# First attention of a two-layer decoder: GpSimd's share of the next tile's first product queued directly behind the second product, the key rope steps behind it

**Profile.** One profiled execution on the slowest core, in us unless ns is written; L12 is line 12 of the kernel. 1 busy time (PEld: TensorE's weight loads), 2 busy tenths in 40 slices (PEclk: granted clock), 3 DMA queues, 4 the chain that ended last, 5 costly groups with the idle time before them and its releaser, 6 DMA issues.

```text
span 1000.6 us, 14480 instructions
## 1 busy us (share of the span) xinstructions
PE 813.4 (81%) x4638; PEld 520.1 (52%) x4638; DVE 734.1 (73%) x1431; ACT 477.8 (48%) x833; POOL 278.1 (28%) x223
## 2 busy tenths in 40 slices
PE   5577877728999998999986961597999978996997
PEld 2455655414555555555553430464555555774576
DVE  3889889887988888888858478856888862343724
ACT  0121121236888887888832363036888832222340
POOL 2678768440555500000003185110000000000000
PEclk9799988977999999999997975699999989999899
DMA  8300101423111511111020002517111100002001
GB/s 297 114 11 32 42 1 42 158 105 111 36 35 35 174 61 30 35 35 35 25 85 0 1 0 84 168 46 253 60 56 57 40 1 22 1 1 85 1 1 43
DMA packets 48221, 60.55 MB, mean 61 GB/s; under 512 B 3558, under 2 KB 40646, under 8 KB 47656
## 3 DMA queue, kind: packets, MB, share of 16 engines
q1 hardware_dynamic: 46596, 58.31, 17.7%
q10 hardware_dynamic: 1572, 1.57, 0.5%
HBM read 39.94 MB, written 16.78 MB: 57 GB/s over the span
## 4 chain that ended last, share of the span: by engine, by line
PE 55%; DVE 19%; ACT 9%; issue 7%; POOL 5%; DMA 3%; SPq 1%; ACTq 0%; DVEq 0%; POOLq 0%
PE psum L545 38%; PE psum L735 14%; ACT R L1112 4%; ACT R L1001 2%; DVE small L1563 2%; DVE R L1371 2%; DVE R L250 2%; POOL R L242 2%; PE psum L757 2%; DVE R L242 1%; POOL R L250 1%; POOL work L1797 1%; SPq L407 1%; DMA R<-in_key_pad 1%; DVE R L1630 1%
## 5 line engine op out<-in xcount | busy, mean ns | idle before, releaser
L1112 ACT ACTIVATE R<-R,negm 128x1024 f32<-128x1024 f32 (+4 forms) x256 | 213.4, 852 | 30.5 <-DVE negm L1487 14.8
L735 PE MATMUL psum<-ident_s,R 128*128 128x128 f32 x1344 | 193.2, 277 | 26.1 <-ACT R L1001 15.0
L1001 ACT ACTIVATE R<-psum 128x512 f32<-128x512 f32 (+4 forms) x287 | 145.9, 513 | 138.8 <-PE psum L545 110.6
L735 PEld LDWEIGHTS psum<-ident_s,R 128*128 128x128 f32 x1344 | 157.8, 142 | 72.8 <-ACT R L1112 47.5
L545 PE MATMUL psum<-R 128*128 128x128 f32 (+4 forms) x736 | 125.8, 329 | 1.7 <-ACT R L1001 0.9
L1500 DVE COPY R<-psum 128x512 f32<-128x512 f32 (+1 forms) x192 | 123.0, 641 | 4.6 <-PE psum L735 4.5
L545 PE MATMUL psum<-qks 96*128 96x512 bf16 (+3 forms) x384 | 117.7, 363 | 5.9 <-DMA qks<-k_parts 3.6
L1886 POOL COPY vst<-R 128x64 f32 (+3 forms) x64 | 18.5, 292 | 346.3 <-PE psum L545 299.9
L545 PEld LDWEIGHTS psum<-R 128*128 128x128 f32 (+1 forms) x736 | 90.5, 157 | 33.4 <-issue 15.0
L545 PE MATMUL psum<-R,vst 128*32 128x512 f32 x768 | 102.1, 604 | 0.0
L1487 DVE CUSTOM_DVE_ANT_0 R<-psum,R 128x1024 f32<-128x1024 f32 x64 | 78.0, 1220 | 17.1 <-issue 11.5
(11 more groups left out here) (258 smaller groups left out, 1253.9 us busy)
## 6 DMA issues: line engine op xcount, KB each, us to landing
qks<-q_parts SPq DMA_DIRECT2D x64, 96.0 KB
qks<-k_parts SPq DMA_DIRECT2D x32, 192.0 KB
R<-in_ctxT SPq DMA_DIRECT2D x2, 2048.0 KB, 8.1
R<-in_W SPq DMA_DIRECT2D x2, 2048.0 KB, 11.0
q_parts<-R SPq DMA_DIRECT2D x8, 384.0 KB, 2.9
qks<-k_parts SPq DMA_DIRECT2D x32, 96.0 KB
R<-R SPq DMA_DIRECT2D x16, 128.0 KB, 2.0
R<-in_attn_mask SPq DMA_DIRECT2D x1, 2048.0 KB, 9.9
```

What stands on the lines that cost most here:

```text
L735: m = pe.transpose(ps[bank][:, k * P:k * P + P], prob_of(p, j)[:, (k0 + k) * P:(k0 + k) * P + P], ident[:])
L1001: return act.activation(o, i, ACT.Copy)
L1112: act.activation(prob_of(p, j)[:, 0:w], tneg[j % 4][:, 0:w], ACT.Exp, bias=negm[:, j % 4:j % 4 + 1], scale=-1.0).then_inc(sg("exped"), 1)
```

**Timings so far.**

- median of 3 runs: 1005.09 us (1002.74 to 1006.5)
- the profiled execution, its own time: 1002.36 us
- its span in the trace: 1000.6 us
- mean granted TensorE clock: 0.928 of full
- PE busy: 813.4 us (81%)
- DVE (VectorE) busy: 734.1 us (73%)
- ACT (ScalarE) busy: 477.8 us (48%)
- POOL (GpSimd) busy: 278.1 us (28%)

**Task.**

```python
# first attention: B, S, D = 2, 512, 256; 16 heads of 16; softmax over the heads g of one token
qkv = (einsum('bsd,de->bse', x, W_qkv) + b_qkv).reshape(B, S, 16, 48)
q, k, v = qkv[..., :16], qkv[..., 16:32], qkv[..., 32:]
scores  = einsum('bshd,bsgd->bshg', q, k) / 4
attn    = softmax(scores, axis=-1)
context = einsum('bshg,bsgd->bshd', attn, v).reshape(B, S, 256)
x = layernorm(x + context @ W_out + b_out)

# cross attention behind it: its keys, from the context of 2 x 1024 rows
kh = (ctx @ Wk.T) per head
kh = kh * cos + rotate_half(kh) * sin          # rope
```

**Change tried.** In the loop over the tiles, GpSimd issues `mix_a(i + 1)`, its share of the next tile's first product, directly behind `mix_b(i)`, its share of the second product. `k0_rope` in the odd tiles and `k0_part2` in the even ones from tile 2 on come behind it. Every instruction is as before, and so is its work; only the order on GpSimd's queue is another.

```diff
             for i in range(NT):
                 n = i // 2
                 mix_b(i)
-                if i % 2:
-                    k0_rope(n)
-                elif n >= 1:
-                    k0_part2(n - 1)
                 if i + 1 < NT:
                     mix_a(i + 1)
                 if i % 2:
+                    k0_rope(n)
                     k0_rest(n)
                 else:
+                    if n >= 1:
+                        k0_part2(n - 1)
                     k0_turned(n)
             k0_part2(3)
```

**Outcome.** Run time went down by 1.1%.

| | before | after |
|---|---|---|
| median | 1003.91 us (1001.03 to 1007.72, 6 runs) | 992.29 us (991.42 to 997.11, 6 runs) |
| ratio | | 0.989, 95% interval 0.9859 to 0.992 |
| span of the profiled execution | 1000.6 us | 990.2 us |
| mean granted TensorE clock | 0.928 | 0.93 |

A forecast was written before the change was run, and what follows sets the result against it. The prediction took VectorE, with GpSimd between, to bound the first attention and VectorE's chain the stages behind; 3 x 2.3 + 3 x 1.0 = 9.9 us, so 1005.1 - 9.9 = 995.2 us, between 991.5 and 999.5.

The forecast's parts named there:

- What bounds the stretch: First attention of the decoder: VectorE with GpSimd between, not TensorE, sets the pace of eight tiles, about 19 us each.
- That products do not overlap: First attention: large products of VectorE and GpSimd don't overlap; each runs from the moment the other's ends.
- The rope tiles, 2.3 us each: Tiles 1, 3 and 5 of the first attention: both products done at 61.1 instead of 63.34, 2.3 us less each.
- The third-part tiles, 1.0 us each: Tiles 2, 4 and 6: without the third key part between the products, the pair ends about 1.0 us earlier.
- That the moved steps cost nothing where they are now: First attention: the rope follows behind, under the reduce of 4.4 us, and is done before the next exponential.
- That all of it reaches the end: Stages behind the first attention: VectorE's chain sets them, so all 9.9 us should reach the end.
- The strongest way to a slower time: First attention: closer tiles stretch TensorE's 8.83 us mixing sum, normalising waits: 1011 us; slower by over 0.5% given 0.02.

**Why the prediction was right, and what was mis-sized in it.**

The cause of the gain: in the first attention, the elementwise products and sums of VectorE and GpSimd that read two inputs from SBUF run one at a time, in order of issue. GpSimd's share of the next first product stood behind the rope steps (odd tiles) or the third key part (even tiles) and so lost its turn. Issued directly behind the second product it runs while VectorE does its residual and moments, and the tile shortens from 20.1 or 18.7 us to 17.6 us. With only the rope steps moved the attention shortened by 7.4 us, with only the third part moved by 3.5 us, with both by 10.7 us; the kernel went from 1003.91 to 992.29 us.

- **What bounds the stretch.** Said to be VectorE with GpSimd between, not TensorE. Right: VectorE's digits in the slices rose, its waits for GpSimd's share went from 11.4 us to 2.8 us, and the mixing sum on TensorE still ended ahead of its use, by 0.7 us in the tile with the lower clock (3.1 us before).
- **That products do not overlap.** Right, and shown in two ways. With the rope's add left out, 4.1 us of shown time, an odd tile gained only 1.4 us, and the mask multiply of 1.16 us showed 4.00 us in its place. Had the shown durations been the instructions' own, the tile would have gained 2.8 us. With 13 of 16 heads on VectorE in place of 11, its larger product took a shorter time by the trace (3.86 us for 4.40) and the tiles went from 17.6 to 16.7 us. The Trainium skill, page "SBUF — State Buffer", section "Who interferes with whom", says of the port pair that the two engines share: "Issue order, not op shape, decides who blocks." It also says that a VectorE instruction with two inputs in SBUF is held by a GpSimd one that reads SBUF, and one with a single SBUF input outside the two-port modes, which a `tensor_scalar` can enter, is not. By that rule, the trace agrees: the products (two inputs in SBUF) take turns, while the reduce stayed at 4.42 us and the residual add, whose other input is in PSUM, at 0.42 us beside GpSimd instructions; a `tensor_scalar` on 128x4 values was held (2.61 us for 0.17).
- **The rope tiles, 2.3 us each.** Right in mechanism, small by 0.1 to 0.2: 20.15 - 17.65 = 2.50, and 2.43 and 2.45 in the two others. The sum itself was off by 0.1: GpSimd's share to 58.2 and 3.0 us for VectorE's product give 61.2 and not 61.1, and with the product's 2.95 us the gain against 63.34 is 2.2 us and not 2.3. Two parts were mis-sized. GpSimd's share was taken as 2.87 us, the duration of one that was issued with the way free; one that is already waiting ends 2.73 us behind the end of VectorE's product (55.15 to 57.88). And when VectorE's own product is the last to end, the reduce starts 0.03 us behind it (60.83 to 60.86), where it started 0.11 us behind GpSimd's (63.34 to 63.45). The two make up 0.22 us, and 2.2 + 0.22 is 2.4, against the 2.43 to 2.50 measured.
- **The third-part tiles, 1.0 us each.** Measured 1.11, 1.13 and 1.12. In tile 2 the third part ended 1.01 us behind VectorE's second product (75.31 to 76.32), and GpSimd's share ended 2.83 us behind the third part (76.32 to 79.15); now it ends 2.75 us behind the product that it waits for (72.72 to 75.47), 0.08 us less. The sum of both was 9.9 us and came out at 10.7.
- **That the moved steps cost nothing where they are now.** Right: with the two rope steps left out and the order of before, the attention ended as much earlier (7.4 us) as with the steps only moved.
- **That all of it reaches the end, because VectorE's chain sets the stages behind.** The outcome was right in the traced pair: behind the attention 828.9 us before and 829.3 us after. The reason holds only for the attention. What follows waits for its result, so the first query projection starts at 187.22 in place of 198.01, 10.8 us earlier; but over the whole span the chain that ended last is TensorE's for 54% and VectorE's for 23%, and in the stages behind it runs mostly through TensorE's matmuls.
- **The strongest way to a slower time**, a mixing sum stretched by the clock until it ends last: it did not come. The mean granted clock was 0.928 and 0.93, and the one longer sum of tiles 1 to 7, 8.83 us, was in the trace before too. No run shows such a stretch, so its price of 1011 us stays untested.
- **The time.** 995.2 us was predicted, 992.29 us measured, inside the range of 991.5 to 999.5. Of the difference of 2.9 us, 1.2 us is the lower start (1003.91 for the kernel before in the longer series, 1005.09 in the first) and 0.8 us the mis-sized terms. The remaining 0.9 us is below what this timing tells apart: an exact copy of the kernel before was timed at 0.9984 of it (0.9967 to 1.0001).

What stays open: with the rope's add left out the attention gave 4.0 us by the trace, but the medians 8.3 us. The medians give more than the attention with the rope steps alone moved too (9.6 for 7.4 us) and with the third part alone moved (5.7 for 3.5), and these two add up to 15.3 us, where the whole change gave 11.6. So the shares of the two halves stand by the tiles and not by the medians. The kernel before was itself 1.6 us apart between two series taken together. The part behind the attention differs by up to 6 us between traces (828.5 to 834.6 us), and eight matmuls at its start took 3.70 or 5.40 us by the granted clock. Whether that accounts for the 4 us was not shown; the tiles of the trace settle the cause, the whole time of that run does not.

**What to carry to other kernels.**

When two engines take turns, give the turns to the work that the chain needs and let the rest stand behind it in the queue; an instruction of 1.1 us placed one step too early cost 1.1 us in a tile, and two of them 2.5. Price such an instruction by the end of the other engine's and not by its shown duration, which is mostly waiting: 4.1 us shown ended 1.1 us behind the instruction that held it, and to leave it out gave 1.4 us. And read the gain from the distance between tiles, as a held-up instruction counts as busy and a list of waits leaves it out.

**What the runs showed of the hardware.**

- A small VectorE instruction is held up to the end of GpSimd's too. The `tensor_scalar` on 128x4 values (line 1351) takes 0.17 us where GpSimd is idle. In tile 4 it took 2.61 us before and 1.48 us after, and ended 0.03 us behind GpSimd's share, which ended at 117.92 and at 110.66. It has a single input in SBUF, as the reduce has, which was not held. Before, and then after:

```profile
115.04 2.88 POOL L242 TENSOR_TENSOR R<-R 128x1280 f32<-128x1280 f32 x1
...
115.34 2.61 DVE L1351 TENSOR_SCALAR small<-mv 128x4 f32<-128x4 f32 x1
```

```profile
104.94 5.72 POOL L242 TENSOR_TENSOR R<-R 128x1280 f32<-128x1280 f32 x1
...
109.21 1.48 DVE L1351 TENSOR_SCALAR small<-mv 128x4 f32<-128x4 f32 x1
```

- GpSimd's share shows 2.87 us when it is issued with the way free, but ends 2.73 us behind the instruction that it waited for: about 0.14 us of it lies under the wait.
- In the taking of turns heads differ in price: from the end of the other's instruction, 2.95 us for 11 heads on VectorE is 0.27 us a head, and 2.73 us for 5 heads on GpSimd is 0.55 us a head. Two heads of both products moved to VectorE shortened a tile of the changed kernel by 0.9 us.
